# Placing the attention values with fewer DMAs, and another order of projections in a round

## The chip, the cores and the metric

The kernel runs on one core of a Trainium2 chip. The metric is the time of one execution on the device in microseconds; the median of several runs is given, and one execution was profiled.

## The reference

Two cross-attention layers, one after the other, over x (4 x 2048 x 512) with a context of 77 rows per batch, 16 heads of 32:

```python
# layer 0
xn, fn = layernorm(x) * gamma_x + beta_x, layernorm(ctx) * gamma_f + beta_f
q, k, v = xn @ Wq, fn @ Wk, fn @ Wv
x1 = x + softmax(q k^T / sqrt(32)) v
# layer 1
Q, K, V = x1 @ Wq1.T + bq, ctx @ Wk1.T + bk, ctx @ Wv1.T + bv
y = softmax(Q K^T / sqrt(32)) V @ W_o.T + b_o + x1
out = layernorm(y) * ln_gamma + ln_beta
```

## The kernel before

**Precision.** Every product is made of three: high by high, high by low and low by high. ScalarE takes the high half of a result out of PSUM (`take_high`), VectorE the low half (`take_low`, L1111 and L1114).

**Blocks, rounds and steps.** The rows of x are cut into 16 blocks of 512 rows (4 tiles of 128). Round m does the attention of layer 0 of block m and of layer 1 of block m - 1, each in 8 units (one tile, 8 of the 16 heads). So a round has 16 steps, named (layer, unit): (0,0) to (0,7), (1,0) to (1,7). Rounds run from -1 to 17; rounds 2 to 13 are a hardware loop of one round per turn on each engine, and the others are written out.

**A unit.** TensorE makes the scores of a unit two steps ahead (L774); VectorE finds the top of each head and subtracts it (L1134, L1142, `prob`); ScalarE takes the exponential twice, as a 16-bit high half and in full (L927, L928); GpSimd makes the low half (`low_part`, L572); the sync queue (SP) turns both halves by DMA_TRANSPOSE (L430, L433); TensorE multiplies them with the value image (L790, `heads_out`); VectorE inverts the denominators (L1151) and scales the heads into x1 or zc (L1162). There is one bank of `heads_out`, two of scores, three of `misc`.

**Items between the units.** `plan` gives each step up to two further items: the first is put midway into the second. They are, for each tile or quarter t of a block: zT, xT, cT (transposition of the normed x, of x1 and of the layer 1 heads, L742), qa and qb (query projections of layers 0 and 1, 12 products each, L655) and wo (output projection, L756). qa0 needs all four zT, qb0 all four xT; the scores of a layer's first unit need its q1, of its second unit q3. `where` gives the round of each item relative to its block.

**GpSimd** also adds x to x1 (`add_x`, L540), makes x1b = x1 + output bias (`bias_x1`, L552), which the low take of wo adds (L1105), makes the norm's columns from the statistics (four small operations, L497 to L503) and the two passes of `finish` with gamma and beta (L561, L563). ScalarE applies the norms: `normalise` (zn, L860) and `apply_last` (L901). ScalarE also copies the keys of a block to `k_now` (L917).

**The start.** Keys and values of both layers are made once. The values of each layer are staged in `vst` (77 rows) and placed in images in memory, `v_images`, with heads side by side over 128 partitions; 12 pieces per half of the heads, for each of 4 batches one DMA with runs of 33 numbers of 16 bits (`place`, L371). Both layers share `vst`: ScalarE's first value of layer 0 (`value_high`, L850) waits for the placement of layer 1. The sync queue issues all DMAs of the kernel, in order; the transpositions of the first units stand behind `place(1)` and the first loads (L389) and copies of x tiles (`keep`, L401).

Of the kernel before, what the change touches and what calls it, by code (L numbers as in the profile page):

```python
# [8 lines left out]
F16 = mybir.dt.float16  # L9
# [4 lines left out]
P = 128  # L14
# [27 lines left out]
def build(nc, x, ctx_in, ctxT_in, wq0, wk0, wv0, gx, bx, gf, bf, w1T, bq1, bk1, bv1, woT, bo, lng, lnb, out):  # L42
# [31 lines left out]
    def is_int(n, top):  # L74
# [14 lines left out]
    plan = {(0, 0): ("cT2", "wo1"), (0, 1): ("xT3", "wo2"), (0, 2): ("cT3", "qb0"), (0, 3): (None, "wo3"),  # L89
# [3 lines left out]

    plan_0 = {(0, 2): (None, "zT0"), (0, 3): (None, "zT1"), (0, 4): (None, "zT2"), (0, 5): (None, "zT3"),
              (0, 6): (None, "qa0"), (0, 7): (None, "qa1"), (1, 0): (None, "qa2"), (1, 1): (None, "qa3"),
              (1, 2): (None, "xT0"), (1, 3): ("xT1", "xT2")}
    plan_16 = {(0, 0): ("cT2", "wo1"), (0, 1): ("xT3", "cT3"), (0, 2): (None, "qb0"), (0, 3): (None, "qb1"),
               (0, 4): (None, "qb2"), (0, 5): (None, "qb3"), (0, 6): (None, "wo2"), (0, 7): (None, "wo3"),
               (1, 4): ("cT0", None), (1, 5): (None, "wo0"), (1, 6): ("cT1", None)}
    plan_17 = {(0, 0): ("cT2", "wo1"), (0, 1): ("cT3", "wo2"), (0, 2): (None, "wo3")}  # L100

    def plan_of(m):
        return {0: plan_0, BLOCKS: plan_16, BLOCKS + 1: plan_17}.get(m, plan) if isinstance(m, int) else plan


    where = {(kind, t): {"zT": -1, "qa": -1, "xT": t // 3, "qb": 1, "cT": 1 + t // 2, "wo": 1 + (t + 2) // 3}[kind]
# [22 lines left out]
    SPLIT = Order(lambda m: [i for i in items_of_round(m) if i[0] != "wo"], where, FIRST)  # L129

# [39 lines left out]
    with ctx:  # L170
# [21 lines left out]
        v_now = [sb(f"v_now{l}", [P, 2, 2 * SLOTS, VW], F16) for l in range(2)]  # L192
        cols = sb("cols", [P, 10, KC])
        GX, BX, GF, BF, BQ, BK, BQ0, BKS, ZERO = range(9)
# [5 lines left out]
        x1 = sb("x1", [P, TILES, D])  # L200
        x1b = sb("x1b", [P, TILES, D])
# [44 lines left out]
        s_x1b = sem("x1_biased")  # L246
# [31 lines left out]
        s_vlow = sem("values_low")  # L278
        s_bias0 = sem("query_bias_made")
# [6 lines left out]
        w_raw = [x1, x1b]  # L286
# [11 lines left out]
        v_images = [nc.dram_tensor(f"value_images{l}", (B, P, 2, 2 * SLOTS, VW), F16, kind="Internal").ap()  # L298
                    for l in range(2)]
        vst = q_all[:, 2 * KC * ROWS:2 * KC * ROWS + staging].rearrange("p (i h v) -> p i h v", i=2 * B, h=H)  # L300
# [20 lines left out]
        def vnow(l, i, half, s, n):  # L321
            return v_now[l][:, i, half * SLOTS + s:half * SLOTS + s + n, :]
# [15 lines left out]
        def _(sp):  # L338
            def raw(n):
                earlier = [i for i in range(n) if RAW[i] == RAW[n]]  # L340
                if earlier:
                    sp.wait_ge(s_wlow, earlier[-1] + 1)
                sp.dma_start(w_raw[RAW[n]][:], jobs[n][0]).then_inc(s_wraw[RAW[n]], 16)
# [14 lines left out]
            for l in LAYERS:  # L358
                zeros = v_now[l][:].rearrange("p i s v -> p (i s v)").unsqueeze(1).to_broadcast([P, B, 4 * SLOTS * VW])
                sp.dma_start(v_images[l].rearrange("b p i s v -> p b (i s v)"), zeros).then_inc(s_vzero, 16)  # L360
# [912 lines left out]
```

## Time and profile before

| | |
|---|---|
| time, median of 3 runs | 1266.35 us (1264.3 to 1266.39) |
| profiled execution | 1265.89 us, span of its instructions 1264.2 us |
| TensorE busy | 1069.3 us, 85% of the span; granted clock 0.944 |
| VectorE, ScalarE, GpSimd busy | 898.7 (71%), 728.4 (58%), 809.5 us (64%) |
| DMA | 161.49 MB on the sync queue, 55.6% of the engines' time |

A busy share is a mean over stages with different limits. Rows of the trace name an engine, a line of the kernel, the output and its inputs; a time in brackets is idle time ahead of the instruction and what ended it.

### The profile page before, as it was taken

The page shows a single profiled execution, that of the slowest core. Times are in us where ns is not written, and L with a number is a line of the kernel's source. Part 1 is how long each engine was busy: PE and PEld are TensorE (multiplying, and loading weights), DVE is VectorE, ACT ScalarE, POOL GpSimd, SP SyncE. Part 2 cuts the span into 40 slices and gives each one's busy share as a digit, 9 for nine tenths or more (in the row PEclk, how much of TensorE's full clock was granted, in tenths as well). Part 3 has the DMA queues.
Part 4 walks back from the last instruction along what each step waited for, and adds up shares of the span by engine and source line. Part 5 has one row for each costly group of instructions (what it writes and reads, how often), then busy time and mean ns, then how long its engine had stood idle before and what let it go on. Part 6 is the DMA issues. An engine that isn't in the chain of part 4 may idle for free.

```text
span 1264.2 us, 27097 instructions
## 1 busy us (share of the span) xinstructions
PE 1069.3 (85%) x8688; PEld 835.6 (66%) x8688; DVE 898.7 (71%) x1859; ACT 728.4 (58%) x1119; POOL 809.5 (64%) x1041
## 2 busy tenths in 40 slices
PE   6733278999999898989899999989898989999884
PEld 4522256777777677777777767767676767776663
DVE  5631367778777787878777877778787877777664
ACT  3321256565666666665666665666666566665542
POOL 3100246586867677686868786867768686867754
PEclk9957589999999999999999999999999999999898
DMA  8321757656474646565565657474656566564532
GB/s 280 84 47 16 186 123 143 128 127 155 110 167 102 170 89 161 124 149 119 144 137 128 148 112 169 102 173 93 162 112 152 118 147 138 120 130 103 118 66 76
DMA packets 403958, 162.06 MB, mean 128 GB/s; under 512 B 369299, under 2 KB 369811, under 8 KB 403911
## 3 DMA queue, kind: packets, MB, share of 16 engines
q1 hardware_dynamic: 403911, 161.49, 55.6%
q8 instruction: 23, 0.38, 0.1%
q14 instruction: 24, 0.20, 0.0%
HBM read 39.42 MB, written 21.32 MB: 48 GB/s over the span
## 4 chain that ended last, share of the span: by engine, by line
PE 31%; POOL 19%; issue 18%; DVE 10%; ACT 7%; SPq 7%; DMA 3%; POOLq 1%; ACTq 1%; DVEq 0%
PE misc L655 16%; SPq L371 6%; POOL x1b L552 6%; PE scores L774 5%; POOL part L572 5%; PE misc L756 5%; DVE prob L1142 3%; PE heads_out L790 3%; POOL zc L561 3%; POOL rstd L499 3%; DVE xT L1114 2%; ACT prob L928 2%; DVE top L1134 2%; PE misc L742 2%; DMA probT<-part 1%
## 5 line engine op out<-in xcount | busy, mean ns | idle before, releaser
L572 POOL TENSOR_TENSOR part<-prob,part 128x616 f16<-128x616 f32 x256 | 348.3, 1361 | 323.6 <-ACT prob L928 316.2
L655 PE MATMUL misc<-xT,w_q 128*128 128x512 f32 x1536 | 401.1, 408 | 20.4 <-DVE xT L1114 19.0
L655 PEld LDWEIGHTS misc<-xT,w_q 128*128 128x128 f32 x1536 | 281.8, 190 | 90.0 <-DVE xT L1114 29.6
L927 ACT ACTIVATE part<-prob 128x616 f16<-128x616 f32 x256 | 182.6, 713 | 196.2 <-DVE prob L1142 147.7
L774 PE MATMUL scores<-k_now,q_all 128*128 128x308 f16 x1536 | 254.0, 303 | 36.0 <-DVE q_all L1111 31.6
L790 PE MATMUL heads_out<-v_now,probT 128*128 128x66 f16 (+1 forms) x3840 | 190.6, 202 | 76.4 <-DMA probT<-part 47.5
L790 PEld LDWEIGHTS heads_out<-v_now,probT 128*128 128x128 f16 x3840 | 163.3, 99 | 138.2 <-issue 96.5
L756 PE MATMUL misc<-w_o,cT 128*128 128x512 f32 x768 | 204.7, 409 | 11.2 <-DVE cT L1114 9.3
L1134 DVE TENSOR_REDUCE top<-scores 128x8 f32<-128x616 f32 x256 | 200.0, 781 | 18.6 <-PE scores L774 16.2
L1142 DVE TENSOR_TENSOR prob<-scores,top 128x616 f32<-128x616 f32 x256 | 203.6, 795 | 7.7 <-POOL part L572 1.9
L1111 DVE SCALAR_TENSOR_TENSOR q_all<-misc,cols,q_all 128x512 f16<-128x512 f32 x128 | 96.0, 750 | 140.8 <-ACT q_all L892 139.5
L774 PEld LDWEIGHTS scores<-k_now,q_all 128*128 128x128 f16 x1536 | 135.6, 100 | 79.7 <-issue 29.4
L928 ACT ACTIVATE prob<-prob 128x616 f32<-128x616 f32 x256 | 180.0, 703 | 0.0
L892 ACT ACTIVATE q_all<-misc,cols 128x512 f16<-128x512 f32 x128 | 87.7, 685 | 144.5 <-PE misc L655 144.5
L756 PEld LDWEIGHTS misc<-w_o,cT 128*128 128x128 f32 x768 | 138.7, 190 | 48.1 <-DVE cT L1114 14.6
L1114 DVE TENSOR_TENSOR xT<-misc,xT 128x512 fp32r<-128x512 f32 x128 | 87.4, 685 | 26.0 <-ACT xT L894 25.8
L917 ACT ACTIVATE k_now<-k_all 32x616 f16 (+1 forms) x128 | 91.9, 718 | 2.3
L894 ACT ACTIVATE xT<-misc 128x512 fp32r<-128x512 f32 x128 | 73.2, 585 | 29.4 <-PE misc L742 29.0
L540 POOL TENSOR_TENSOR x<-x,xin 128x512 f32<-128x512 f32 x64 | 82.1, 1282 | 11.9 <-DVE x L1162 11.9
L901 ACT ACTIVATE zc<-zc,shift,rstd 128x512 f32<-128x512 f32 x64 | 52.0, 813 | 61.3 <-POOL shift L503 61.3
L552 POOL TENSOR_TENSOR x1b<-x,rows_bc 128x512 f32<-128x512 f32 x64 | 82.0, 1282 | 0.2 <-DVE zc L1105 0.2
L1114 DVE TENSOR_TENSOR cT<-misc,cT 128x512 fp32r<-128x512 f32 x64 | 44.1, 689 | 53.5 <-ACT cT L894 53.5
(88 smaller groups left out, 1094.7 us busy)
## 6 DMA issues: line engine op xcount, KB each, us to landing
xnew<-x SPq DMA_DIRECT2D x64, 256.0 KB, 2.8
xin<-xnew SPq DMA_DIRECT2D x64, 256.0 KB, 2.4
result<-zc SPq DMA_DIRECT2D x64, 256.0 KB, 2.5
v_now<-value_images SPq DMA_DIRECT2D x32, 396.0 KB, 3.7
probT<-part SPq DMA_TRANSPOSE x512, 2.6
value_images<-v_now SPq DMA_DIRECT2D x2, 1584.0 KB, 7.7
x1b<-w_turned SPq DMA_DIRECT2D x2, 1024.0 KB, 8.7
x<-w_turned SPq DMA_DIRECT2D x1, 1024.0 KB, 6.5
```

The costliest lines, as they stand in the source:

```text
L552: pool.tensor_tensor(x1b[:, t, :], x1[:, t, :], rows_bc[:, 0, :], ALU.add).then_inc(s_x1b, 1)
L572: pool.tensor_tensor(parts[LO][u % 2][:, 0:UK], prob[u % 2], parts[HI][u % 2][:, 0:UK], ALU.subtract).then_inc(s_plow, 1)
L655: mm = pe.matmul(dst, w[a][:, k, g * P:(g + 1) * P], act[b][:, k, :], start=(n == 0), stop=(n == 3 * KC - 1))
L756: mm = pe.matmul(bank, cT[i][:, k, t * P:(t + 1) * P], w_o[j][:, k, :], start=(n == 0), stop=(n == 3 * KC - 1))
L774: mm = pe.matmul(scores[:, half, g, 0:GK], q[i][:, 2 * half + g, t * P:(t + 1) * P], k_now[layer][:, j, 2 * half + g, :], start=(r == 0), ...
L790: mm = pe.matmul(y[:, h0 * VW:h1 * VW], probT[i][u % TURNS][:, c, :], vnow(layer, j, half, s, h1 - h0), start=(c == 0 and i == HI and j == ...
L927: act.activation(parts[HI][u % 2][:, 0:UK], p, ACT.Exp).then_inc(s_phigh, 1)
L928: act.activation(p, p, ACT.Exp).then_inc(s_exp, 1)
L1111: dve.scalar_tensor_tensor(dst, src, cols[:, bias_col[kind], t:t + 1], high, ALU.add, ALU.subtract).then_inc(s_low, 1)
L1114: dve.tensor_tensor(dst, src, high.bitcast(F32), ALU.subtract).then_inc(s_low, 1)
L1134: dve.tensor_reduce(mx, s, AX.X, ALU.max).then_inc(s_top, 1)
L1142: dve.tensor_tensor(prob[u % 2].rearrange("p (g h c) -> p g h c", g=2, c=C), s, mx.unsqueeze(3).to_broadcast([P, 2, GH, C]), ALU.subtract) ...
```

## The change

The value images get another layout, in which one partition holds both halves of a head pair and their high and low parts side by side; `place` issues 12 DMAs per layer, each over all batches, with runs of 132 numbers. The value operand of the heads products is then a strided view. The output bias is added to the values of layer 0 (softmax weights sum to 1), which takes it into x1; the query bias of layer 1 is corrected for it once (`second_query_bias`). `x1b` and `bias_x1` are gone; x1 has two buffers that alternate by round, so the hardware loop makes two rounds per turn. `plan` has a new order, and the loads, copies, norms and statistics are moved to fit it; qb0 and qb1 are made at the end of the round before that of their scores.

```diff
-    plan = {(0, 0): ("cT2", "wo1"), (0, 1): ("xT3", "wo2"), (0, 2): ("cT3", "qb0"), (0, 3): (None, "wo3"),
-            (0, 4): (None, "qb1"), (0, 5): (None, "qb2"), (0, 6): (None, "qb3"), (0, 7): ("zT0", "zT1"),
-            (1, 0): ("zT2", "zT3"), (1, 1): (None, "qa0"), (1, 2): (None, "qa1"), (1, 3): (None, "qa2"),
-            (1, 4): ("cT0", "qa3"), (1, 5): (None, "wo0"), (1, 6): ("cT1", "xT0"), (1, 7): ("xT1", "xT2")}
...
-    plan_16 = {(0, 0): ("cT2", "wo1"), (0, 1): ("xT3", "cT3"), (0, 2): (None, "qb0"), (0, 3): (None, "qb1"),
-               (0, 4): (None, "qb2"), (0, 5): (None, "qb3"), (0, 6): (None, "wo2"), (0, 7): (None, "wo3"),
-               (1, 4): ("cT0", None), (1, 5): (None, "wo0"), (1, 6): ("cT1", None)}
+    plan = {(0, 0): ("cT2", "qb2"), (0, 1): (None, "qb3"), (0, 2): ("zT0", "wo1"), (0, 3): ("zT1", "cT3"),
+            (0, 4): ("zT2", "wo2"), (0, 5): ("zT3", "wo3"), (0, 6): (None, "qa0"), (0, 7): (None, "qa1"),
+            (1, 0): (None, "qa2"), (1, 1): (None, "qa3"), (1, 2): ("xT0", "xT1"), (1, 3): (None, "xT2"),
+            (1, 4): ("cT0", "xT3"), (1, 5): (None, "wo0"), (1, 6): ("cT1", "qb0"), (1, 7): (None, "qb1")}
+    plan_16 = {(0, 0): ("cT2", "qb2"), (0, 1): (None, "qb3"), (0, 2): ("cT3", "wo1"), (1, 0): (None, "wo2"),
+               (1, 1): (None, "wo3"), (1, 4): ("cT0", None), (1, 5): (None, "wo0"), (1, 6): ("cT1", None)}
...
-    where = {(kind, t): {"zT": -1, "qa": -1, "xT": t // 3, "qb": 1, "cT": 1 + t // 2, "wo": 1 + (t + 2) // 3}[kind]
+        return {BLOCKS: plan_16, BLOCKS + 1: plan_17}.get(m, plan) if isinstance(m, int) else plan
...
+    where = {(kind, t): {"zT": -1, "qa": -1, "xT": 0, "qb": t // 2, "cT": 1 + t // 2, "wo": 1 + (t + 2) // 3}[kind]
...
+    def side(kind, t, odd):
+        return (odd + where[kind, t]) % 2
...
-        v_now = [sb(f"v_now{l}", [P, 2, 2 * SLOTS, VW], F16) for l in range(2)]
...
+        v_now = [sb(f"v_now{l}", [P, SLOTS, 2, 2, VW], F16) for l in range(2)]
...
-        x1 = sb("x1", [P, TILES, D])
-        x1b = sb("x1b", [P, TILES, D])
+        x1 = [sb(f"x1_{i}", [P, TILES, D]) for i in range(2)]
...
-        v_images = [nc.dram_tensor(f"value_images{l}", (B, P, 2, 2 * SLOTS, VW), F16, kind="Internal").ap()
+        v_images = [nc.dram_tensor(f"value_images{l}", (P, B, SLOTS, 2, 2, VW), F16, kind="Internal").ap()
...
-            return v_now[l][:, i, half * SLOTS + s:half * SLOTS + s + n, :]
+            return v_now[l][:, s:s + n, half, i, :]
...
+                if n == 6:
+                    sp.wait_ge(s_bias1, KC)
...
+            sp.dma_start(rows_bc[:, 0, :], bo.partition_broadcast(P)).then_inc(s_rows, 16)
...
-                v = v_images[LAYERS[q]].rearrange("b p i (half s) v -> p b i half s v", half=2)
-                src = vst.rearrange("p (n i) (half h) v -> p n i half h v", i=2, half=2)
+                v = v_images[LAYERS[q]].rearrange("p n s e i v -> p n s (e i v)")
+                src = vst.rearrange("p n h e i v -> p n h (e i v)")
                 for h, s, a, b, p0 in places:
-                    for n in range(B):
-                        sp.dma_start(v[p0:p0 + b - a, n, :, :, s, :], src[a:b, n, :, :, h, :]).then_inc(s_place, 16)
+                    sp.dma_start(v[p0:p0 + b - a, :, s, :], src[a:b, :, h, :]).then_inc(s_place, 16)
...
-            for c, src in enumerate((bo, lng, lnb)):
-                sp.dma_start(rows_bc[:, c, :], src.partition_broadcast(P)).then_inc(s_rows, 16)
+            sp.dma_start(cols[:, BO, :], bo.rearrange("(k p) -> p k", p=P),
+                         allow_slow_non_contiguous=True).then_inc(s_bo, 16)
+            for c, src in enumerate((lng, lnb)):
+                sp.dma_start(rows_bc[:, 1 + c, :], src.partition_broadcast(P)).then_inc(s_rows, 16)
...
@@ -444,32 +448,32 @@
                         if at == (0, 2):
                             store(m - 2, 0)
                         elif at == (0, 3):
+                            renew_values(1, m - 1)
+                        elif at == (0, 4):
                             keep(m + 1, 0)
-                            renew_values(1, m - 1)
                         elif at == (0, 5):
-                            store(m - 2, 1)
+                            load(m + 2, 0)
                         elif at == (0, 6):
                             keep(m + 1, 1)
-                            load(m + 2, 0)
+                            store(m - 2, 1)
                         elif at == (0, 7):
                             load(m + 2, 1)
                         elif at == (1, 0):
                             keep(m + 1, 2)
+                        elif at == (1, 1):
                             load(m + 2, 2)
-                        elif at == (1, 1) and not late:
-                            store(m - 2, 2)
                         elif at == (1, 2):
                             keep(m + 1, 3)
+                        elif at == (1, 3):
                             load(m + 2, 3)
-                            if isinstance(m, int) and m == -1:
+                            renew_values(0, m + 1)
+                            if not late:
+                                store(m - 2, 2)
+                        elif at == (1, 4):
+                            store(m - 2, 2 if late else 3)
+                            if m == -1:
                                 raw(6)
-                        elif at == (1, 3):
-                            if not late:
-                                store(m - 2, 3)
-                            renew_values(0, m + 1)
                         elif at == (1, 5) and late:
-                            store(m - 2, 2)
-                        elif at == (1, 6) and late:
                             store(m - 2, 3)
...
-            def bias_x1(b, t):
-                if not exists(b):
-                    return
-                if isinstance(b, int) and b == 0:
-                    pool.wait_ge(s_rows, 16 * 4)
-                    pool.wait_ge(s_wlow, len(jobs))
-                pool.wait_ge(s_x1, b * TILES + (t + 1))
-                if exists(b - 1):
-                    pool.wait_ge(s_low, MISC.done("wo", t, b - 1))
-                pool.tensor_tensor(x1b[:, t, :], x1[:, t, :], rows_bc[:, 0, :], ALU.add).then_inc(s_x1b, 1)
+                    r = x1[odd][:, t, :]
+                    pool.tensor_tensor(r, r, xin[:, t, :], ALU.add).then_inc(s_x1, 1)
...
+                        steady = not is_int(m, 0)
                         if at == (0, 1):
                             finish(m - 2, 0)
-                        elif at == (0, 2):
-                            bias_x1(m - 1, 1)
+                            if steady:
+                                x_columns(m + 1, 2)
+                        elif at == (0, 3):
+                            if steady:
+                                x_columns(m + 1, 3)
+                            add_x(m, 0, odd)
+                        elif at == (0, 4):
                             last_columns(m - 2, 1)
-                        elif at == (0, 3):
-                            if not late:
-                                bias_x1(m - 1, 2)
-                                last_columns(m - 2, 2)
...
+                        elif at == (0, 5):
+                            add_x(m, 1, odd)
                             finish(m - 2, 1)
...
-                            add_x(m, 1)
-                        elif at == (0, 6) and not is_int(m, 0):
-                            x_columns(m + 1, 3)
                         elif at == (0, 7):
-                            add_x(m, 2)
+                            add_x(m, 2, odd)
                         elif at == (1, 0) and not late:
-                            finish(m - 2, 2)
+                            last_columns(m - 2, 2)
                         elif at == (1, 1):
-                            add_x(m, 3)
+                            last_columns(m - 2, 2 if late else 3)
+                            add_x(m, 3, odd)
                         elif at == (1, 2):
                             if late:
-                                bias_x1(m - 1, 2)
-                                last_columns(m - 2, 2)
+                                last_columns(m - 2, 3)
                             else:
-                                finish(m - 2, 3)
-                        elif at == (1, 3) and late:
-                            bias_x1(m - 1, 3)
-                            last_columns(m - 2, 3)
+                                finish(m - 2, 2)
+                            if not is_int(m, -1):
+                                x_columns(m + 2, 0)
+                        elif at == (1, 3):
+                            finish(m - 2, 2 if late else 3)
+                            if not is_int(m, -1):
+                                x_columns(m + 2, 1)
...
+                            finish(m - 2, 3)
                         elif at == (1, 7):
-                            bias_x1(m, 0)
...
-                round_(m)
-            with pool.Fori(2, STEADY) as m:
-                round_(m)
+                round_(m, m % 2)
+            with pool.Fori(2, STEADY, 2) as m:
+                for odd in range(2):
+                    round_(m + odd, odd)
...
-            turned_from = {"zT": zn, "xT": x1, "cT": zc}
+            def second_query_bias():
+                pe.wait_ge(s_bo, 16)
+                pe.wait_ge(s_wraw[1], 16 * 3)
+                for g in range(KC):
+                    for k in range(KC):
+                        mm = pe.matmul(key_bank(3)[:, g:g + 1], w_raw[1][:, k, g * P:(g + 1) * P],
+                                       cols[:, BO, k:k + 1], start=(k == 0), stop=(k == KC - 1))
+                    mm.then_inc(s_bias1, 1)
+            turned_from = {"zT": zn, "cT": zc}
             projections = {"qa": (w_q0, xT), "qb": (w_q1, xT)}
...
                     pe.wait_ge(s_sub, n - 2)
+                elif u == 1:
+                    pe.wait_ge(s_bq1, 1)
...
+                        do_misc(m, odd, layer, u, 1, midway=lambda: do_misc(m, odd, layer, u, 0))
+                        if is_int(m, -1) and (layer, u) == (1, 3):
+                            second_query_bias()
...
-        bias_col = {"qa": BQ0, "qb": BQ}
+        bias_col = {"qa": BQ0, "qb": BQ1}
...
+                        elif at == ((1, 2) if late else (1, 1)):
                             apply_last(m - 2, 2)
-                        elif at == (0, 6):
+                        elif at == ((1, 3) if late else (1, 2)):
                             apply_last(m - 2, 3)
...
-                        elif layer == 0 and u >= 5 and not is_int(m, -1):
-                            for t in {5: (0,), 6: (1, 2), 7: (3,)}[u]:
+                        elif layer == 0 and not is_int(m, -1):
+                            for t in {0: (0,), 1: (1,), 2: (2,), 4: (3,)}.get(u, ()):
                                 normalise(m + 1, t)
...
+                if n == 1:
+                    dve.wait_ge(s_rows, 32)
+                bias = bv_bc[0:C, :] if LAYERS[q] else rows_bc[0:C, 0, :]
+                dve.tensor_tensor(vf[b % 2][0:C, :], value_bank(b)[0:C, :], bias, ALU.add).then_inc(s_vfull, 1)
...
-                    dve.wait_ge(s_x1b, b * TILES + (t + 1))
-                    dve.tensor_tensor(zc[:, t, :], bank_of(kind, t, b), x1b[:, t, :], ALU.add).then_inc(s_low, 1)
+                    dve.wait_ge(s_x1, b * TILES + (t + 1))
+                    dve.tensor_tensor(zc[:, t, :], bank_of(kind, t, b), x1[side(kind, t, odd)][:, t, :],
+                                      ALU.add).then_inc(s_low, 1)
...
-                to = (x1, zc)[layer][:, t, half * (D // 2):(half + 1) * (D // 2)]
-                if layer == 0 and exists(b - 1):
-                    dve.wait_ge(s_x1b, (b - 1) * TILES + (t + 1))
+                to = (x1[odd], zc)[layer][:, t, half * (D // 2):(half + 1) * (D // 2)]
...
+                late = isinstance(m, int) and m == BLOCKS
+                table = {(0, 0): (x_stats, x_aggr, m + 1, 2), (0, 2): (x_stats, x_aggr, m + 1, 3),
+                         (0, 3): (last_stats, last_aggr, m - 2, 1), (0, 7): (last_stats, last_aggr, m - 2, 2),
+                         (1, 0): (last_stats, last_aggr, m - 2, 3), (1, 1): (x_stats, x_aggr, m + 2, 0),
+                         (1, 2): (x_stats, x_aggr, m + 2, 1), (1, 6): (last_stats, last_aggr, m - 1, 0)}
+                if late:
+                    table = {(0, 3): table[0, 3], (1, 1): table[0, 7], (1, 2): table[1, 0], (1, 6): table[1, 6]}
+                at = table.get((layer, u))
...
+                        if isinstance(m, int) and (m, layer, u) == (-1, 1, 4):
+                            dve.wait_ge(s_bias1, KC)
+                            dve.tensor_tensor(cols[:, BQ1, :], cols[:, BQ, :], key_bank(3)[:, 0:KC],
+                                              ALU.subtract).then_inc(s_bq1, 1)
+                            dve.wait_ge(s_bq1, 1)
```

## Rows read from the trace of the kernel before

**Rows 1.** Busy time of each engine by stage (engine's us, instructions), granted clock, DMA share, GB/s.

```profile
57.00:83.40 26.40, 0.00 (x0) 0.00 (x0) 2.68 (x5) 1.78 (x3) 0.00 (x0) 0.52 0.32 54
108.00:148.70 40.70, 0.00 (x0) 0.00 (x0) 4.62 (x10) 0.67 (x2) 2.29 (x5) 0.52 0.48 127
148.70:247.20 98.50, 84.30 (x707) 65.21 (x707) 72.39 (x148) 61.64 (x96) 56.75 (x76) 0.92 0.64 131
247.20:1133.80 886.60, 819.93 (x6864) 643.34 (x6864) 685.09 (x1448) 568.94 (x884) 649.22 (x821) 0.98 0.59 134
1133.80:1264.20 130.40, 101.38 (x790) 77.25 (x789) 83.27 (x171) 58.90 (x89) 82.83 (x102) 0.92 0.42 91
```

**Rows 2.** The sync queue at the start: start, duration; first the durations of L371.

```profile
L371 SPq DMA_DIRECT2D value_images<-q_all x96: 552/816/967, 38.6 to 123.7; - x96
...
38.63 39.24 SPq L371 DMA_DIRECT2D value_images<-q_all  x48
77.92 0.53 SPq L343 DMA_DIRECT2D x1b<-w_turned  x1
...
84.91 39.64 SPq L371 DMA_DIRECT2D value_images<-q_all  x48
...
126.18 1.44 SPq L401 DMA_DIRECT2D xin<-xnew  x2
...
141.22 1.67 SPq L430 DMA_TRANSPOSE probT<-part  x1
```

**Rows 3.** Waits, all engines: us in total, times, longest.

```profile
ACT q_all L850 <- DMA value_images<-q_all: 25.1, 1, 25.1
```

**Rows 4.** TensorE in order of time: steady rounds, and one piece of the tail.

```profile
247.22 1.66 PE L756 MATMUL misc<-w_o,cT 128*128 128x512 f32 x6
...
605.70 0.73 PE L790 MATMUL heads_out<-v_now,probT 128*128 128x66 f16 x15
...
621.09 1.58 PE L774 MATMUL scores<-k_now,q_all 128*128 128x308 f16 x6 [2.21 <-DVE q_all L1111]
...
624.96 0.95 PE L774 MATMUL scores<-k_now,q_all 128*128 128x308 f16 x6
...
629.51 3.06 PE L655 MATMUL misc<-xT,w_q 128*128 128x512 f32 x12 [1.09 <-DVE xT L1114]
...
633.66 3.06 PE L655 MATMUL misc<-xT,w_q 128*128 128x512 f32 x12
...
641.30 0.95 PE L774 MATMUL scores<-k_now,q_all 128*128 128x308 f16 x6
...
645.88 0.95 PE L774 MATMUL scores<-k_now,q_all 128*128 128x308 f16 x6
...
650.04 0.95 PE L774 MATMUL scores<-k_now,q_all 128*128 128x308 f16 x6
...
652.25 0.95 PE L774 MATMUL scores<-k_now,q_all 128*128 128x308 f16 x6
...
1133.80 1.66 PE L756 MATMUL misc<-w_o,cT 128*128 128x512 f32 x6
...
1197.75 11.43 PE L655 MATMUL misc<-xT,w_q 128*128 128x512 f32 x48
```

**Rows 5.** GpSimd and ScalarE in order of time, ahead of step (0,7).

```profile
679.26 1.29 POOL L561 TENSOR_TENSOR zc<-zc,rows_bc 128x512 f32<-128x512 f32 x1
...
681.89 1.35 POOL L572 TENSOR_TENSOR part<-prob,part 128x616 f16<-128x616 f32 x1
683.20 1.28 POOL L552 TENSOR_TENSOR x1b<-x,rows_bc 128x512 f32<-128x512 f32 x1
...
685.83 0.82 ACT L901 ACTIVATE zc<-zc,shift,rstd 128x512 f32<-128x512 f32 x1 [1.27 <-POOL shift L503]
686.55 1.50 ACT L860 ACTIVATE zn<-xnew,shift,rstd 128x512 f32<-128x512 f32 x2
687.96 0.67 ACT L892 ACTIVATE q_all<-misc,cols 128x512 f16<-128x512 f32 x1
```

More of the change, by code:

```diff
@@ L283, in build @@
         s_bks = sem("small_columns")
-        w_raw = [x1, x1b]
+        w_raw = x1
         RAW = (0, 1, 0, 1, 0, 1, 1)
@@ L416, in renew_values @@
                 if isinstance(b, int) and b == 0:
[L417 removed]
+                    sp.wait_ge(s_place, 16 * len(places) * 2)
                 else:
@@ L436, in round_ @@
             def round_(m):
-                late = isinstance(m, int) and m == BLOCKS
+                late = m == BLOCKS
                 for layer in range(2):
@@ L559, in finish @@
                 r = zc[:, t, :]
+                if isinstance(b, int) and b == 0 and t == 0:
+                    pool.wait_ge(s_rows, 16 * 4)
                 pool.wait_ge(s_applied, b * TILES + (t + 1))
@@ L620, in round_ @@
                             if late:
-                                bias_x1(m - 1, 2)
-                                last_columns(m - 2, 2)
-                            else:
-                                finish(m - 2, 3)
-                        elif at == (1, 3) and late:
-                            bias_x1(m - 1, 3)
-                            last_columns(m - 2, 3)
-                        elif at == (1, 4) and late:
-                            finish(m - 2, 2)
-                        elif at == (1, 5):
-                            if late:
-                                finish(m - 2, 3)
-                            elif not is_int(m, -1):
-                                for t in range(3):
-                                    x_columns(m + 2, t)
+                                last_columns(m - 2, 3)
+                            else:
+                                finish(m - 2, 2)
@@ L806, in _ @@
             for m in range(FIRST, 2):
-                round_(m)
-            with pe.Fori(2, STEADY) as m:
-                round_(m)
+                round_(m, m % 2)
+            with pe.Fori(2, STEADY, 2) as m:
+                for odd in range(2):
+                    round_(m + odd, odd)
             for m in range(STEADY, BLOCKS + 2):
-                round_(m)
-        targets = {"zT": xT, "xT": xT, "cT": cT}
+                round_(m, m % 2)
         def high_low(kind, t, b, i):
@@ L978, in _ @@
             for m in range(FIRST, 2):
-                round_(m)
-            with act.Fori(2, STEADY) as m:
-                round_(m)
+                round_(m, m % 2)
+            with act.Fori(2, STEADY, 2) as m:
+                for odd in range(2):
+                    round_(m + odd, odd)
             for m in range(STEADY, BLOCKS + 2):
-                round_(m)
+                round_(m, m % 2)
         @block.vector
@@ L1207, in round_ @@
                         if done:
-                            norm_heads(*done)
+                            norm_heads(odd, *done)
                         if stats:
                             second_part(b, t)
-                        if isinstance(m, int) and m == -1 and layer == 1 and u == 0:
+                        if isinstance(m, int) and (m, layer, u) == (-1, 0, 5):
                             dve.wait_ge(s_bias0, KC)
@@ L1221, in _ @@
             for m in range(FIRST, 2):
-                round_(m)
-            with dve.Fori(2, STEADY) as m:
-                round_(m)
+                round_(m, m % 2)
+            with dve.Fori(2, STEADY, 2) as m:
+                for odd in range(2):
+                    round_(m + odd, odd)
             for m in range(STEADY, BLOCKS + 2):
-                round_(m)
+                round_(m, m % 2)
             for t in range(1, TILES):
```

103 lines of the change are left out of this document (37 added, 66 removed).

## The prediction

> **What bounds the kernel now.** I read the busy times by stage first, then the sync queue, then one steady round on TensorE, then what ends the waits of that round. The stages [rows 1] show two holes ahead of the attention loop: TensorE does nothing from 57 to 83.4 us and again from 108 to 148.7 us. Then come 13 rounds, in which it is busy 92% of the time, and a tail of 130 us. Both holes have one cause [rows 2]: the value images are placed by 2 x 48 DMAs, and each holds the sync queue for about 0.82 us, 39.2 and 39.6 us in all. While the first 48 go out, ScalarE waits 25.1 us to reuse the staging tile [rows 3]. While the second 48 go out, every transposition of probabilities stands behind them in the same queue; the first is issued at 141.2 us.
>
> The two rows of L756 [rows 4] are the first products of rounds 2 and 15, so a steady round takes (1133.80 - 247.22) / 13 = 68.2 us. A step with a projection repeats every 4.15 us, one with a transposition in its middle takes 4.58 (0.43 more), one with only two transpositions 2.21 (1.35 without them). A round has twelve projections and twelve transpositions: 12 x 4.15 + 4 x 1.35 + 12 x 0.43 = 60.4 us. So 7.8 us of a round are waits. The largest is before the scores of step (0,7), which need qb3 of the step just before: 2.2 us, after which these scores take 1.58 us against 0.95, as the granted clock has fallen; the step is 3.87 us long (621.09 to 624.96) where the like one has 2.21. Together 3.9 us. Another 1.1 us is the wait of qa0 for the last zT. Behind the qb3 wait stands GpSimd [rows 5]: finish, low part, x1b, the four small column operations (684.5 to 685.8), then ScalarE's last norm, two zn, and only then the high half of qb3.
>
> **The change part by part.** The sum is made against the profiled 1265.9 us (span 1264.2), 0.4 below the median of the three runs.
>
> *Placement.* Each new DMA takes all four batches and both halves in one contiguous run of 264 bytes instead of four of 66. At most 77 partitions x 4 runs = 308 runs were in a DMA before and are after; their number falls from 96 to 24. I price each at the 0.82 us of the old; the bounds are 0.55 and 0.97, the shortest and longest of them. First hole: 12 x 0.82 = 9.9 us, done at 48.5 us, before the vector engine has the next values; the wait of 25.1 us goes. Second hole: the second placement starts 25.1 us sooner and takes 9.9 instead of 39.6, 29.7 us less. Behind it the queue still has its own chain of 15.0 us to the first transposition (126.2 to 141.2) [rows 2]. It holds three waits of an xnew load for the landing of an xin copy. Now keep and load alternate, which makes four: about 1 us more, and the column of the output bias is one more DMA. I take 1.5 us. The second query bias on TensorE (16 one-column products) runs inside this chain. Sum: -25.1 - 29.7 + 1.5 = -53.3. Of the DMA price only the second twelve lie on the path, so its bounds move this by -3 and +2; with the chain -50 to -57. The work that ends at 108 us [rows 1] also comes 25.1 us sooner and then has the second query bias to do, so it is ready only shortly before the queue, near 86 against 88 us, and nothing more is to be had here.
>
> *Filling the pipeline, rounds 0 and 1.* qb0 and qb1 of block 0 move into the end of round 0, where TensorE waits for the first softmaxes. The stage has 98.5 - 84.3 = 14.2 us without TensorE [rows 1]; two products of 3.1 us can lie there, and other steps become short. I take -4, bounds 0 and -8.
>
> *x1b removed.* Bias in the layer 0 values, x1 on two sides: GpSimd loses four operations of 1.28 us a round [rows 5]. They matter only in the chain to qb3. That chain is cut anyway, since qb3 moves to (0,1), five steps ahead of its scores. So the removal has no price of its own beyond that.
>
> *New order in a round.* Removed: the wait before (0,7) with its slow clock, 3.9 us; the wait of qa0, as zT3 is now made in the middle of wo3, 1.1 to 1.4; small waits of wo2 and qb0, about 1. That is nearly all of the 7.8. Added are two new places.
>
> First, steps (1,2), (1,3), (1,4) have only transpositions, three in a row: TensorE needs 2.2 + 1.8 + 2.2 = 6.2 us. The vector engine is busy 685.1 / 13 / 16 = 3.3 us a step [rows 1], and all three carry its usual work: 9.9 us. ScalarE has xT0, the last norm and two key copies ahead of xT1 there. Allowing 0.6 us of lead, the three steps cost 3.1 us.
>
> Second, step (0,3) is short as well, and a late chain runs into it. At (0,1) GpSimd has the low part (1.35), finish (two of 1.29) and then the columns of x tile 2 (about 1.3). Its low part waits for an exponential that comes after cT2 and so ends near 3.6 us into (0,1); the columns end 7.5 us into that step, or 3.3 us into (0,2). ScalarE's zn of tile 2 waits for them, and in its order a key copy and the high half of zT0 stand behind that (0.75 + 0.6 + 0.6), so zT0 is high 0.6 us into (0,3). The vector engine takes zT0 low ahead of a softmax subtraction, of wo1 and of the norm of heads that frees heads_out: norm done 3.6 us into (0,3), where TensorE is ready at 1.65. That costs 2 us; nothing if finish gets done sooner, 3 if the clock falls too.
>
> The clock: the one row with a wait of 2.2 us is followed by the lower level [rows 4], 1.2 instead of 2.4 GHz, and lost 1.7 us. Two places now have waits just under that. I take 1.2 us a round for both together, bounds 0 and 3.5. The Trainium skill (TensorE: Matmul & The Clock Gate, Part 1) says that the throttled state is the default and that activity releases it; by that, both places would lose the clock in every round, and 3.5 would stand in the sum in place of 1.2, 30 us more over 13 rounds.
>
> New round: 60.4 + 3.1 + 2.0 + 1.2 = 66.7 us, 1.5 less than 68.2; over 13 rounds -20. Bounds: 63.5 (without the second place and the clock, -61) and 69 (clock at 3.5, +10). GpSimd and the vector engine stay under it (649.2 / 13 = 50 us less 5, and 52.7 us).
>
> *Two rounds per loop.* The steady round keeps its length from before the loop to its end (68.2 on average), so I see no cost of a turn: 0.
>
> *Tail.* qb0 and qb1 of the last block run in round 15 and no longer stand alone in front of its scores, and wo2 and wo3 go under its first softmaxes: before, the four qb of the last block run alone in one piece of 11.43 us [rows 4]. Half of that is 5.7, wo2 and wo3 give some 3 more, and the steps that take qb0 and qb1 become about 1 longer: -8, bounds -3 and -12.
>
> **Sum.** 1265.9 - 53.3 - 4 - 20 - 8 = 1180.6, so 1180 us.
>
> **The rivals.**
> *The round is freed entirely.* If the lead of the vector engine covers the short steps, a round is 62 to 64 us: at 63, 13 x 5.2 = 68 us, total 1133. For it: the vector engine has 23% slack [rows 1]. Against it: the slack lies in the long steps, and it can't run further ahead than two score banks.
> *The new waits eat the gain.* At 69 to 70 us a round the placement alone remains: 1265.9 - 53 - 4 + 17 - 8 = 1218. For it: three short steps in a row, with 5.2 us of GpSimd work in each of (1,2) and (1,3).
> *The placement doesn't get shorter.* If a DMA's issue took time by bytes, 24 would cost what 96 did and the holes stay: 1234. Against it: a copy of 1 MB holds the queue 0.53 us [rows 2].
> *Slower: the values are read in pieces.* The value operand of the heads products now lies in runs of 66 bytes, 264 apart, where it was contiguous. Fifteen products take 0.73 us and a column of 308-wide products in the scores 0.95 / 6 / 308 = 0.51 ns [rows 4], so 66 columns stream in 34 ns of the 49 a product takes. If the pieces doubled the streaming, each product would take 68, 0.28 us per unit, 73 us over 256 units; on top of the forecast that is 1253, and it is slower from a factor of about 2.1 on. The Trainium skill (SBUF — State Buffer, Door 1) says that an access that crosses to a new 16-byte line pays a penalty. Pieces of 66 bytes cross hardly more lines than one run of 132, so by that rule the factor would be near 1.1 (an estimate from that page) and hidden.
>
> **How the numbers follow.** A round between 65 and 68.4, placement as priced: 0.55, times 1158 to 1203. Freed entirely: 0.21. Gain eaten: 0.18. Placement not shorter: 0.04. Pieces slow: 0.02 (it must exceed a factor of 2.1). The range leaves out the last two and the outer part of the second and third: 1142 to 1215. What a measurement of this kernel can tell from no change is 0.2%, 2.5 us. Faster 0.97, same 0.01, slower 0.02.
>
> **What would show it.** First product of the heads near 95 us instead of 148.8; 24 placement DMAs of 0.82 us each; no wait of ScalarE for the staging tile. In a steady round no wait of scores for qb3; instead waits of the heads products at (0,3) (2 us) and (1,3) (about 2 us), the latter for the vector engine's norm; rounds of 66.7 us; last block's scores about 10 us after its round starts. I am wrong if placement DMAs take longer than 1 us, if heads products take over 0.8 us, or if the round is under 65 or over 68.4 us.

## The result: 49.6 us faster, where 86 were forecast

| | before | after |
|---|---|---|
| median | 1266.4 us (4 runs, 1264.3 to 1269.4) | 1216.7 us (4 runs, 1212.6 to 1218.3) |
| ratio | | 0.9601 [0.957, 0.9632] |
| profiled execution, span | 1265.9, 1264.2 us | 1218.3, 1216.4 us |
| TensorE busy, granted clock | 1069.3 us (85%), 0.944 | 1080.3 us (89%), 0.951 |

The time lies 1.7 us above the range, and 36.7 us above the forecast. Ahead of the loop the placement came out close to its forecast. The sync queue after, and the first heads product (the answer to [rows 2]):

```profile
39.34 10.10 SPq L374 DMA_DIRECT2D value_images<-q_all  x12
...
61.02 9.95 SPq L374 DMA_DIRECT2D value_images<-q_all  x12
...
88.57 1.41 SPq L434 DMA_TRANSPOSE probT<-part  x1
```
```profile
97.41 1.16 PE L791 MATMUL heads_out<-v_now,probT 128*128 128x66 f16 x15 [10.71 <-DMA probT<-part]
```

Twice twelve DMAs of 0.83 us; the first transposition is issued at 88.6 us, which was forecast at 88. The wait of [rows 3] is gone.

The rest is measured from rows that both kernels have: VectorE's first norm of layer 0 heads in blocks 0, 2 and 15. Before, then after:

```profile
150.68 0.41 DVE L1162 TENSOR_TENSOR x<-heads_out,rden 128x256 f32<-128x256 f32 x1
...
259.29 0.41 DVE L1162 TENSOR_TENSOR x<-heads_out,rden 128x256 f32<-128x256 f32 x1
...
1146.11 0.41 DVE L1162 TENSOR_TENSOR x<-heads_out,rden 128x256 f32<-128x256 f32 x1
```
```profile
99.30 0.41 DVE L1162 TENSOR_TENSOR x<-heads_out,rden 128x256 f32<-128x256 f32 x1
...
209.95 0.41 DVE L1162 TENSOR_TENSOR x<-heads_out,rden 128x256 f32<-128x256 f32 x1
...
1112.19 0.43 DVE L1162 TENSOR_TENSOR x<-heads_out,rden 128x256 f32<-128x256 f32 x1
```

| stretch | before | after | difference | forecast |
|---|---|---|---|---|
| start to block 0 | 150.7 | 99.3 | -51.4 | -53.3 |
| block 0 to block 2, and block 15 to the end | 108.6 + 118.1 | 110.6 + 104.2 | -11.9 | -4 - 8 |
| block 2 to block 15: 13 rounds | 886.8 | 902.2 | +15.4 | -20 |

So nearly the whole miss (35.4 of 37.4 us in these rows) is in the 13 rounds: 69.4 us each, not 66.7. They are not alike: from norm to norm of the next block they take 67.5 and 71.7 to 72.7 us in turn (the last two, at the exit of the loop and behind it, 69.1 and 66.3). The long ones hold the edge of the loop, where each engine jumps back to the start of the loop's body. One edge (start of round 8), VectorE and then TensorE:

```profile
611.84 0.43 DVE L1162 TENSOR_TENSOR zc<-heads_out,rden 128x256 f32<-128x256 f32 x1
614.82 0.80 DVE L1136 TENSOR_REDUCE top<-scores 128x8 f32<-128x616 f32 x1 [2.56 <-issue]
...
618.69 0.70 DVE L1058 BATCH_NORM_STATS2 stat<-xnew 128x6 f32<-128x512 f32 x1 [1.38 <-issue]
```
```profile
614.15 0.73 PE L791 MATMUL heads_out<-v_now,probT 128*128 128x66 f16 x15
617.38 0.96 PE L775 MATMUL scores<-k_now,q_all 128*128 128x308 f16 x6 [2.50 <-DVE prob L1144]
618.07 2.72 PE L644 MATMUL misc<-xT,w_q 128*128 128x512 f32 x6
620.59 1.05 PE L741 MATMUL misc<-ident,zc 128*128 128x128 f32 x4
```

VectorE has nothing to wait for and does nothing for 2.56 us ("issue"), TensorE's scores wait 2.50 us for it, and after that six products take 2.72 us, against 1.65 elsewhere: the clock has fallen (granted clock 0.81 from 614 to 623 us). The table of DMA queues between 250 and 1000 us counts packets that bring instructions (packets, MB, share): before, then after.

```profile
q8 instruction: 4, 0.07, 0.0%
q14 instruction: 8, 0.07, 0.0%
```
```profile
q8 instruction: 53, 0.87, 0.5%
q14 instruction: 34, 0.28, 0.1%
```

A body of one round stayed where it was: before, q8 brings one packet from 300 to 1060 us. A body of two is brought in anew, and at the edge above the packets stand closer: from 612 to 620 us q8 brings two and q14 three, from 590 to 612 us, nearly three times as long, one and three.

### The profile page after: what moved, and what is told of

Read it like the earlier page. It is cut to its first block, busy times and chain, and to the rows that moved or that the text cites. A ratio compares the mean times of both kernels' runs of the same rounds, so it can differ in the third digit from the quotient of the medians.

```text
span 1216.4 us, 26715 instructions
## 1 busy us (share of the span) xinstructions
PE 1080.3 (89%) x8720; PEld 852.8 (70%) x8720; DVE 896.7 (74%) x1860; ACT 728.5 (60%) x1119; POOL 731.5 (60%) x977
## 3 DMA queue, kind: packets, MB, share of 16 engines
q8 instruction: 78, 1.28, 0.4%
## 4 chain that ended last, share of the span: by engine, by line
PE 57%; issue 11%; ACT 11%; DVE 8%; POOL 6%; DMA 3%; SPq 2%; ACTq 1%; POOLq 0%; DVEq 0%
PE misc L644 23%; PE misc L755 11%; PE scores L775 11%; PE heads_out L791 8%; PE misc L741 4%; ACT k_now L920 3%; DVE prob L1144 2%; POOL zc L556 2%; ACT prob L931 2%; ACT xT L897 2%; DMA probT<-part 2%; ACT part L930 1%; ACT zc L904 1%; POOL part L567 1%; POOL rstd L503 1%
## 5 line engine op out<-in xcount | busy, mean ns | idle before, releaser
L644 PE MATMUL misc<-xT,w_q 128*128 128x512 f32 x1536 | 406.2, 411 | 3.9 <-DVE xT L1116 3.9
L644 PEld LDWEIGHTS misc<-xT,w_q 128*128 128x128 f32 x1536 | 286.0, 193 | 64.3 <-DVE xT L1116 4.7
L775 PE MATMUL scores<-k_now,q_all 128*128 128x308 f16 x1536 | 258.6, 307 | 14.9 <-DVE prob L1144 14.9
L755 PE MATMUL misc<-w_o,cT 128*128 128x512 f32 x768 | 210.6, 415 | 0.1
L775 PEld LDWEIGHTS scores<-k_now,q_all 128*128 128x128 f16 x1536 | 138.1, 101 | 58.4 <-DVE prob L1144 16.7
L755 PEld LDWEIGHTS misc<-w_o,cT 128*128 128x128 f32 x768 | 141.5, 194 | 30.2 <-DVE xT L1116 1.3
L556 POOL TENSOR_TENSOR zc<-zc,rows_bc 128x512 f32<-128x512 f32 x61 | 78.0, 1278 | 5.2 <-ACT zc L904 5.2
L558 POOL TENSOR_TENSOR zc<-zc,rows_bc 128x512 f32<-128x512 f32 x61 | 78.1, 1281 | 4.8
```

The costliest lines, as they stand in the source:

```text
L556: pool.tensor_tensor(r, r, rows_bc[:, 1, :], ALU.mult).then_inc(s_fin, 1)
L644: mm = pe.matmul(dst, w[a][:, k, g * P:(g + 1) * P], act[b][:, k, :], start=(n == 0), stop=(n == 3 * KC - 1))
L755: mm = pe.matmul(bank, cT[i][:, k, t * P:(t + 1) * P], w_o[j][:, k, :], start=(n == 0), stop=(n == 3 * KC - 1))
L775: mm = pe.matmul(scores[:, half, g, 0:GK], q[i][:, 2 * half + g, t * P:(t + 1) * P], k_now[layer][:, j, 2 * half + g, :], start=(r == 0), ...
```

## The experiments

All comparisons are of medians, of five runs or more (four for the changed kernel itself). They were made on three chips, on which the kernel before took 1265.1 us (experiments 1, 2, 3, 5), 1261.6 (7 to 10) and 1266.0 (4, 6, 11, 12). So a difference between two experiments can be some 4 us off where they ran on different chips; the ratios are each to the kernel before on the same chip. "Written out" is, on the named engines, this edit:

```diff
-            with dve.Fori(2, STEADY, 2) as m:
-                for odd in range(2):
-                    round_(m + odd, odd)
+            for m in range(2, STEADY):
+                round_(m, m % 2)
```

**1. All four engines written out.**

> The changed kernel with rounds 2 to 13 written out on all four engines that looped over them, nothing else changed. In its trace the time from zT0 to zT0 of one round is 66.9 us inside a turn and 72.3 to 73.3 across the loop's edge, five times, and 69.0 at the exit: 33 us in all beyond 66.9. Theory A, the turn of the larger loop body costs this: about 1184 us, all rounds 66.9, no idle time of VectorE ahead of the tops and statistics at the start of every second round. Rival B, the even rounds are slow for a reason of their own (two sides of x1): still 1217. Rival C, code that is not in a loop comes in no faster than the loop's edge lets it: idle time of this kind in every round, 1217 or more.

1202.2 us, ratio to before 0.9507 [0.9493, 0.9521]: 14.5 less than the changed kernel, not 33. No "issue" row is left on VectorE, so theory A holds for the cause, but not for the size: the rounds are 67.5 and 69.0 us in turn, not 66.9. The 33 us had been taken against the rounds inside a turn as if every round could be so short; without any edge, too, every other round is longer by 1.4 us. Why, step (0,3) of one of these shows, and (1,3) of every round:

```profile
691.32 0.66 PE L740 MATMUL misc<-ident,zc 128*128 128x128 f32 x4 [0.61 <-DVE xT L1113]
693.68 1.18 PE L790 MATMUL heads_out<-v_now,probT 128*128 128x66 f16 x15 [1.70 <-DVE x L1159]
694.67 1.73 PE L774 MATMUL scores<-k_now,q_all 128*128 128x308 f16 x6
696.01 2.12 PE L754 MATMUL misc<-w_o,cT 128*128 128x512 f32 x6
...
727.69 1.16 PE L790 MATMUL heads_out<-v_now,probT 128*128 128x66 f16 x15 [2.08 <-DVE zc L1159]
728.66 1.73 PE L774 MATMUL scores<-k_now,q_all 128*128 128x308 f16 x6
```

The two waits are those that the forecast named, of its size. Behind them scores take up to 1.73 us in place of 0.95: from 210 to 1025 us that is so at (1,4) in 12 of 12 rounds and at (0,4) in 6 of 12. In between the waits, 34 us apart, the clock is full (granted 0.57 from 693.6 to 697.6 us, 1.00 from 698.0 to 727.6, 0.61 from 727.6 to 732.0).

**2. VectorE alone written out.**

> The changed kernel with rounds 2 to 13 written out on VectorE alone; TensorE, ScalarE and GpSimd keep their loop of two rounds per turn. If the idle time of VectorE ahead of its top and its statistics is the whole cost of the edge (2.6 and 1.4 us at one edge): about 1184 us. If another engine's turn sets it and VectorE only shows it: 1217 still. If both take part: in between, with the other engine's idle time now in view at the edge.

1218.6 us: nothing is gained. VectorE has no idle time of this kind any more, and TensorE has its own (the waits of TensorE, total, times, longest):

```profile
PE scores L775 <- issue: 12.9, 5, 2.8
```

**3. The three others written out.**

> The counterpart: TensorE, ScalarE and GpSimd written out, VectorE alone with the loop of two rounds per turn. If VectorE's turn is the whole cost: 1217 still, with the same idle time. If it belongs to the others: 1184.

1214.8 us, again next to nothing, with VectorE's idle time back:

```profile
DVE top L1133 <- issue: 14.0, 5, 3.1
```

Each engine alone is enough to hold the edge; the two lie over each other.

**4. TensorE and VectorE written out,** ScalarE and GpSimd in the loop.

> The changed kernel with TensorE and VectorE written out; ScalarE and GpSimd keep the loop of two rounds per turn. With VectorE alone written out it was 1218.6 us, with TensorE, ScalarE and GpSimd written out 1214.8. If TensorE's and VectorE's turns are the cost, either alone enough to keep it: 1202, as with all four written out. If ScalarE's or GpSimd's turn costs too: between 1202 and 1217, with their idle time at the edge.

1203.0 us, as with all four. ScalarE's and GpSimd's turns cost nothing.

**5. The kernel before with two rounds per turn.**

```diff
-            with pe.Fori(2, STEADY) as m:
-                round_(m)
+            with pe.Fori(2, STEADY, 2) as m:
+                for i in range(2):
+                    round_(m + i)
```

> The kernel before with its loop changed to two rounds per turn on the four engines, nothing else. Theory A, the turn of a body of two rounds costs about 6 us on the path: 5 turns and an exit make 33 us, less what the wait for qb3 (2.2 us a round) hides: 1290 to 1300. Rival B, the cost belongs to the new order or to the two sides of x1: 1266, unchanged.

1297.9 us, ratio 1.0264 [1.0243, 1.0286]: 32.8 us slower by the loop alone, with no part of the new order. The waits of both engines at its five edges:

```profile
PE scores L775 <- issue: 18.7, 5, 4.4
```
```profile
DVE top L1137 <- issue: 25.5, 5, 6.6
```

The time lies in the range that theory A gave, in part by luck: its 6 us a turn came from the 33 us of the changed kernel, of which experiment 1 leaves about half. Why a turn costs twice as much in this order was not followed up.

**6. The kernel before, written out.**

> The kernel before with rounds 2 to 13 written out on the four engines. With two rounds per turn it took 32.8 us longer. If a turn of one round costs nothing, as its steady 68.2 us say: 1262 to 1266, no change. If the one-round loop hid a cost of its own in each of its 12 turns (0.2 us of idle time of VectorE): 1260 or less.

1269.9 us, ratio 1.0033 [1.0015, 1.0052]. A turn of one round has no cost that writing it out would save. Why this came out 0.3% slower wasn't followed up.

**7. The placement alone in the kernel before** (`v_images`, `v_now`, `vst` and `place` as changed, nothing else).

> The kernel before with the new image layout and the 24 placement DMAs alone; its order, its x1b and its loop of one round stay. Forecast: 51 to 55 us sooner, 1211 to 1214, with the first heads products near 95 us and heads products of 0.73 us for fifteen. Rival, the strided value operand costs in every unit: 15 heads products over 0.8 us, and rounds longer than 68.2 us.

1210.3 us, ratio 0.9578 [0.9557, 0.96]: 51.2 us. First heads product at 94.9 us; rounds of 68.1. So the placement alone does as well as the whole change: 0.9578 against 0.9601, with intervals that overlap. Its rounds are also as long as those of the new order written out (885.1 / 13 = 68.1): even without the loop's edge the new order gains nothing in a steady round. The strided value operand is free, as the groups of heads products show, before and then with the placement (count, busy us and mean ns, idle before):

```profile
L790 PE MATMUL heads_out<-v_now,probT 128*128 128x66 f16 x2304 | 189.6, 197 | 76.4 <-DMA probT<-part 47.5 <-DVE zc L1162 19.8 <-DVE x L1162 8.8
```
```profile
L788 PE MATMUL heads_out<-v_now,probT 128*128 128x66 f16 x2304 | 190.6, 198 | 47.7 <-DMA probT<-part 20.5 <-DVE zc L1161 19.0 <-DVE x L1161 8.0
```

**8. The late chain to (0,3) cut,** written out.

```diff
                         if at == (0, 1):
-                            finish(m - 2, 0)
                             if steady:
                                 x_columns(m + 1, 2)
+                            finish(m - 2, 0)
...
-                            for part in {0: (0,), 1: (1, 2), 2: (3,)}.get(u, ()):
+                            for part in {0: (0,), 1: (1, 2), 4: (3,)}.get(u, ()):
                                 renew_keys(1, m - 1, part)
```

> The changed kernel written out (1202 us), with two moves against the wait at (0,3): GpSimd makes the columns of x tile 2 ahead of finish at (0,1), and ScalarE copies the fourth part of the layer 1 keys at (0,4) instead of (0,2). Written out, the heads products of (0,3) wait 1.70 us and a transposition 0.61 us in every round, and after them the clock is at the lower level in about every second round: rounds of 67.5 and 68.95, 68.2 on average. Theory (the late chain through GpSimd and the clock that falls behind it): 2.3 us of wait and 0.7 us of clock go, rounds of 65.2, over 14 rounds 42 us, about 1160. Rival, VectorE has no room in the short step anyway and the wait only gets another name: 1200.

1160.3 us, ratio 0.9186 [0.9165, 0.9206]: 41.9 less. The wait at (0,3) is 0.23 us in 9 of 13 rounds and up to 0.99 in the others, the rounds are 64.9 and no longer alternate, so the two sides of x1 had no part in that. The two moves were made together; what each is worth alone was not measured. More came than the one wait: (1,3) still waits 2.08 us, and now the clock stays up behind it:

```profile
637.24 0.73 PE L790 MATMUL heads_out<-v_now,probT 128*128 128x66 f16 x15 [2.08 <-DVE zc L1159]
637.80 0.95 PE L774 MATMUL scores<-k_now,q_all 128*128 128x308 f16 x6
```

Slow scores (over 1.2 us) fall from 18 to 2 in 12 rounds. The same wait costs the clock or not, according to what stands elsewhere in the round. From 300 to 900 us, written out and then with the chain cut (first the stretch, its length, busy times; the granted clock is the number behind GpSimd's):

```profile
300.00:900.00 600.00, 557.20 (x4647) 442.22 (x4645) 462.93 (x990) 386.14 (x601) 395.22 (x525) 0.96 0.64 136
```
```profile
300.00:900.00 600.00, 568.41 (x4890) 447.77 (x4890) 484.08 (x1036) 401.56 (x632) 419.47 (x561) 1.00 0.69 143
```

**9. The layer 0 keys copied earlier,** written out.

```diff
-                            for part in {0: (0,), 1: (1,), 2: (2, 3)}.get(u, ()):
-                                renew_keys(0, m + 1, part)
+                        for part in {(0, 6): (0,), (0, 7): (1,), (1, 0): (2,), (1, 1): (3,)}.get(at, ()):
+                            renew_keys(0, m + 1, part)
```

> The changed kernel written out, with one move against the wait at (1,3): ScalarE copies the four parts of the next layer 0 keys at (0,6), (0,7), (1,0), (1,1) instead of (1,0), (1,1) and two at (1,2), where they stand ahead of the high half of xT1. If that chain sets the wait of 2.08 us at (1,3): 0.7 to 2 us of it go, and with the wait below about 1.5 us perhaps the lower clock at (1,3) and (1,4) too (1.5 us): 1 to 3.5 us a round, 1155 to 1188. If VectorE's work in three short steps sets it, as the forecast says: the wait moves by under 0.5 us, 1195 to 1202.

1190.2 us, 12.0 less: the wait at (1,3) goes from 2.08 to 1.31 us. ScalarE's copies were part of it, the larger part stays:

```profile
653.97 0.73 PE L790 MATMUL heads_out<-v_now,probT 128*128 128x66 f16 x15 [1.31 <-DVE zc L1158]
```

The clock now falls in 9 of 12 rounds, at (0,4) alone.

**10. Both.**

> Both moves together. If the two places are independent, the gains add: with the first theory of both, rounds of 62 to 64 us, 1115 to 1145. If each place holds the other's slack: less than the sum.

1153.6 us, ratio 0.9121 [0.9096, 0.9147]: 48.6 less than written out, where the sum would be 53.9 (from the ratios 48.8 and 51.9 us, a difference hardly clear of noise); the 1115 to 1145 of the first theory is missed. Rounds are 64.3 us with the clock at 1.00. What is left at (1,2) to (1,4) are waits of 0.34, 1.31 and 0.32 us; at (0,3) the wait is between 0.23 and 1.01 us.

**11. Both, and two statistics of VectorE moved out of the short steps.**

> Written out, both moves, and VectorE's statistics of x tiles 0 and 1 at (1,5) and (1,7) instead of (1,1) and (1,2), with GpSimd's columns of them at (1,6) and (1,7). VectorE has no idle time from (1,2) to (1,4), where a wait of 1.31 us of the heads products remains. If VectorE's work sets that wait: 0.8 us of statistics leave the stretch, the wait falls to about 0.5, rounds from 64.2 to 63.4, 1142 to 1145. If not, or if GpSimd's later columns make a new wait: 1153 or more.

1143.1 us, ratio 0.9025 [0.9011, 0.9039]: the fastest here, with rounds of 63.8. The time is the one expected, its place is not, and that is luck: the rounds give 0.5 us each, not 0.8, and another 3 us come ahead of them (block 0 to block 2 takes 107.3 us, in experiment 10 110.4). The wait at (1,3) hardly moves, and that of 0.34 us at (1,2) goes:

```profile
624.34 0.73 PE L790 MATMUL heads_out<-v_now,probT 128*128 128x66 f16 x15
...
627.52 0.73 PE L790 MATMUL heads_out<-v_now,probT 128*128 128x66 f16 x15 [1.23 <-DVE zc L1158]
```

VectorE has no gap from 622.96 to 628.92 in that round, so by the trace its work sets what remains. No run removed that wait; spreading the three short steps, for one, was not tried.

**12. The loop of two rounds with the late chain cut.**

> The changed kernel with its loop of two rounds per turn, and the two moves against the wait at (0,3) (columns of x tile 2 ahead of finish, the fourth part of the keys later). Written out these took it from 1202.2 to 1160.3. If the turn has one price: 1160 and 15 to 17 us, about 1176. If a turn costs the wait and the lower clock behind it (6 us, of which the loss of clock at (0,3) was hidden in the comparison before): 1160 and 5 times 6 and 2, about 1192.

1177.7 us: 17.4 above the same order written out (14.7 by the ratios), as with one price for the turn. The interval of an edge is 68.4 us where the other is 65.0: 3.4 us, five times.

## Why the prediction was wrong

*Two rounds per loop: 0.* **This step failed.** It was argued from the steady length of the round before, that is from a body of one round, and the body was doubled. Measured: 17.2 us in the profiled executions (13 rounds of 902.2 us, written out 885.1; 14.5 by the medians), 17.4 in experiment 12, and 32.8 in the order of before. At the jump back TensorE and VectorE both stand, 2.2 to 3.1 us per turn, while their code is brought in again. The Trainium skill (Runtime: NRT & Kernel Launch, Instruction fetch mechanics) says that the sequencer brings instructions in ahead in blocks of 16 KiB, in straight order, and that a taken branch to a target outside the two blocks now held makes the engine wait for its fetch. The trace agrees: q8 brought 1.28 MB in 78 packets, 16.4 KB each (q14's are half as large); written out there are nearly as many (70), and nobody waits for them. A round of TensorE has 528 matmuls and as many weight loads (6864 / 13 [rows 1]), more than the two blocks that the section names, and before it stayed all the same; here the packets decide. They fit the 2048 instructions that the same section of the Trainium skill gives TensorE: one round fits in them and two do not (an estimate from that section). For VectorE the rows count only 111 instructions a round (1448 / 13), without its waits and branches; why two of its rounds are too many stays open. The section and the count were there before the run.

*New round: 66.7 us.* Written out, the mean is 885.1 / 13 = 68.1. So 1.4 us a round, 18 us in all, is not the loop's. Its terms, with the steps taken from the rounds of experiment 8 (64.9 us, of which 3.0 are waits of TensorE, clock full):

| term | forecast | measured |
|---|---|---|
| steps without the waits below | 60.4 | 61.9 |
| three short steps | 3.1 | 2.4 (0.33 + 2.08) |
| (0,3) | 2.0 | 2.3 (0.61 + 1.70) |
| clock | 1.2 | 1.5, what remains of 68.1 |

The mis-sized term is the first. The four steps of transpositions alone take 2.4 and 1.9 us, not 2.2 and 1.8, which makes 0.7 in all. Three steps in which the weight loads of wo wait for a low take of VectorE (of a cT, or of a zT) take 0.8 more, where the forecast had let all such small waits go. At (1,5) of experiment 8, weight loads:

```profile
641.47 2.63 PEld L754 LDWEIGHTS misc<-w_o,cT 128*128 128x128 f32 x12 [0.33 <-DVE cT L1113]
```

This step is 4.42 us long against 4.13; (0,4) and (0,5) are 4.72 and 4.92 against 4.58. In the written-out kernel the slow steps ahead of (0,5) and (1,5) cover their waits, so the line on the clock is what the clock costs net of that. The late chain at (0,1) was right in place and size, and with it cut the wait went from 2.3 to 0.23 us. That the time then fell on the 1160 expected is in part luck: less of the wait went than expected, and the clock came back at both places, not at (0,3) alone. The short steps were right in place, but a third of their wait was ScalarE's key copies; that VectorE's load is the rest is read from the trace, and no run showed it. On the clock, the rule by which both places would lose it in every round came out for (1,4) and for half the rounds at (0,4): the cost was nearer to 1.2 than to 3.5.

*Placement.* -51.4 of -53.3, and -51.2 alone. The second placement began 23.9 us sooner (84.91 to 61.02), not 25.1. The queue's chain behind it took 17.6 us (70.97 to 88.57), where before it took 16.7 (124.55 to 141.22): the forecast's 15.0 had left out the three broadcasts of rows ahead of 126.18, and its 1.5 more were 0.9.

*Fill and tail.* +2.0 and -13.9, both outside their bounds. By the two plans the first stretch has two qb more than before and the second two fewer, some 8 us of steps (2 x 4.15), which neither term had counted. That together they are the -12 forecast is because these two cancel.

*x1b and the strided operand.* The strided operand costs nothing, as said (experiment 7). That taking x1b away has no price of its own was not tested by itself.

*The rivals.* "The new waits eat the gain" named 69 to 70 us a round and 1218, and the time came out there; but only half of its way there was waits and clock, the other half the loop, which no rival held. That it met the time is in part luck.

## What to carry to other kernels

Before a loop body is made longer, count each engine's instructions in it: an edge that is free with one round can cost 3 to 7 us with two, on several engines at once, and mending one of them shows nothing. When a buffer alternates by round, write the rounds out and compare (alternating by an address instead was not tried here). Price a short step by the engine that feeds it, and an item that moves by what it queues behind: here the order of two operations of GpSimd and one key copy was worth 42 us, nearly as much as the placement.

## What was not expected of the hardware

- A wait of 2.08 us at the same place was followed by the lower clock in 12 of 12 rounds while another wait stood 34 us ahead, and with that one gone the scores behind it were slow only twice in 12 rounds.
- At a loop edge two engines stand at once for code: 12.9 us in five turns on TensorE, 14.0 on VectorE, and only 17 together. In the order of before the same loop costs twice that (32.8 us).
